# One small operand's maximum through TensorE, and its two loads behind the first weight chunk

**Profile.** One profiled execution on the slowest core, in us unless ns is written; L12 is line 12 of the kernel. 1 busy time (PEld: TensorE's weight loads), 2 busy tenths in 40 slices (PEclk: granted clock), 3 DMA queues, 4 the chain that ended last, 5 costly groups with the idle time before them and its releaser, 6 DMA issues.

```text
span 1597.7 us, 23470 instructions
## 1 busy us (share of the span) xinstructions
PE 1586.9 (99%) x8876; PEld 812.6 (51%) x8876; DVE 1029.2 (64%) x2023; ACT 377.9 (24%) x482; POOL 111.1 (7%) x138
## 2 busy tenths in 40 slices
PE   8999999999999999999999999999999999999998
PEld 6545555555555555555455555555555555555554
DVE  7897766666756566665667666657565666665641
ACT  3772222121222122222122121212221212121210
POOL 1100000000000000000000000000000000000000
PEclk9999999999999999999999999999999999999999
DMA  9523112221122221122221122211222211222211
GB/s 396 189 110 130 53 63 92 92 92 54 60 71 92 92 92 52 53 79 92 92 87 43 54 92 92 92 62 57 65 92 92 92 53 54 77 92 92 66 53 40
DMA packets 32965, 139.39 MB, mean 87 GB/s; under 512 B 4144, under 2 KB 6448, under 8 KB 27824
## 3 DMA queue, kind: packets, MB, share of 16 engines
q1 hardware_dynamic: 27904, 121.69, 20.8%
q0 software_dynamic: 4464, 16.25, 4.3%
q10 hardware_dynamic: 576, 1.16, 0.2%
HBM read 103.36 MB, written 35.73 MB: 87 GB/s over the span
## 4 chain that ended last, share of the span: by engine, by line
PE 94%; DVE 4%; ACT 1%; issue 1%; DMA 0%; DVEq 0%; ACTq 0%
PE out_ps L1013 27%; PE out_ps L1019 27%; PE out_ps L1015 27%; PE conv_ps L993 10%; PE out_ps L1073 2%; DVE wst L714 1%; DVE wbound L696 1%; ACT wst L507 0%; PE t_ps L1006 0%; DMA xsp<-in_g 0%; PE t_ps L1008 0%; ACT out_ps L497 0%; DVE yt_mem L670 0%; DVE amax L599 0%; DVE asel L734 0%
## 5 line engine op out<-in xcount | busy, mean ns | idle before, releaser
L1013 PE MATMUL out_ps<-wst,yt_mem 128*128 128x512 f16 x1984 | 588.9, 378 | 1.0 <-DVE yy_mem L724 0.8
L1015 PE MATMUL out_ps<-wst,yt_mem 128*128 128x512 f16 x1984 | 589.3, 378 | 0.0
L1019 PE MATMUL out_ps<-wst,yt_mem 128*128 128x512 f16 x1984 | 588.7, 378 | 0.0
L678 DVE SCALAR_TENSOR_TENSOR yy_mem<-yy_mem,yb 128x256 f32<-128x256 f32 x240 | 105.6, 481 | 363.2 <-ACT yy_mem L444 363.2
L1015 PEld LDWEIGHTS out_ps<-wst,yt_mem 128*128 128x128 f16 x1984 | 192.3, 97 | 235.4
L1019 PEld LDWEIGHTS out_ps<-wst,yt_mem 128*128 128x128 f16 x1984 | 158.5, 97 | 175.6
L1013 PEld LDWEIGHTS out_ps<-wst,yt_mem 128*128 128x128 f16 x1984 | 160.5, 97 | 155.3 <-issue 1.2
L662 DVE SCALAR_TENSOR_TENSOR xsp<-yy_mem,scl,xsp 128x1024 f16<-128x1024 f32 x120 | 153.8, 1282 | 96.0 <-ACT xsp L437 96.0
L444 ACT ACTIVATE yy_mem<-conv_ps,es 128x512 f32<-128x512 f32 x120 | 82.5, 688 | 545.1 <-PE conv_ps L993 545.1
L437 ACT ACTIVATE xsp<-yy_mem,scl 128x1024 f16<-128x1024 f32 x120 | 137.8, 1148 | 281.5 <-DVE yy_mem L658 281.5
L993 PE MATMUL conv_ps<-xsp,g_sp 128*128 128x256 f16 x1440 | 176.6, 272 | 0.0
(11 more groups left out here) (111 smaller groups left out, 823.3 us busy)
## 6 DMA issues: line engine op xcount, KB each, us to landing
xq<-in_xq SPq DMA_DIRECT2D x32, 1026.5 KB, 6.7
wst<-in_xr SPq DMA_DIRECT2D x62, 512.0 KB, 4.0
out<-wst SPq DMA_DIRECT2D x62, 512.0 KB, 2.7
wst<-in_wt SPq DMA_DIRECT2D x8, 2048.0 KB, 32.6
b_rows_table<-bst SPq DMA_DIRECT2D x1, 1536.0 KB, 6.9
bst<-b_parts_scratch SPq DMA_DIRECT2D x18, 64.0 KB, 2.6
xsp<-in_g SPq DMA_DIRECT2D x1, 768.0 KB, 5.2
b_parts_scratch<-bst SPq DMA_DIRECT2D x1, 588.0 KB, 15.7
```

The costliest lines, as they stand in the source:

```text
L678: link(nc.vector.scalar_tensor_tensor(ys[:, i * PAIRS:(i + 1) * PAIRS], yt32[:, 0:PAIRS], b, yt32[:, PAIRS:J], ALU.add, op))
L1013: nc.tensor.matmul(out_ps[:, c, :], yh, w_part(c, k, 0), start=(k == 0), stop=False)
L1015: nc.tensor.matmul(out_ps[:, c, :], yh, w_part(c, k, 1), start=False, stop=False)
L1019: nc.tensor.matmul(out_ps[:, c, :], yl, w_part(c, k, 0), start=False, stop=False)
```

**Timings so far.**

| what | value |
|---|---|
| median of 3 runs | 1600.39 us (1599.13 to 1600.75) |
| profiled execution | 1599.46 us, span 1597.7 us |
| PE (TensorE matmul) busy | 1586.9 us, 99% |
| DVE (VectorE) busy | 1029.2 us, 64% |
| ACT (ScalarE) busy | 377.9 us, 24% |
| POOL (GpSimd) busy | 111.1 us, 7% |
| mean DMA rate over the span | 87 GB/s |
| mean DMA rate, first 60 us | 358 GB/s |

**Reference program.**

```python
c = conv1d(x, cond_weight, groups=4, pad=4) + (cond @ c_weight.T)[:, :, None] + cond_bias
y = einsum('bsd,od->bso', c, ffn_weight) + ffn_bias        # 2048 x 2048
A, B = lora_A[adapter_of_sample], lora_B[adapter_of_sample]  # 3 adapters of rank 16
out = x + y + where(use_lora, (c @ A.T) @ B.T, 0)
```

**Modification.** The two loads of raw A and raw B are issued on SyncE's queue behind weight chunk 0 and not on ScalarE's. A's maximum over the partitions goes by TensorE (diagonal, matmul by ones, reduction) and not by GpSimd. VectorE's work on A (its maximum, the scale, the low half) moves from between the transposes of sample 0 to between the low halves of weight chunk 0, and ScalarE's high half of A goes behind the high half of unit 3. The matmul that spreads A's maximum stands ahead of the raw convolution of sample 1, and the later spreads are counted one higher.

```diff
@@ -232,12 +232,13 @@
 
         LOOP0, LOOP1 = 2, N - 2
 
-        X_PMAX = 3
-
-
-        SPREAD_W = [1, 3, 4, 5]
+        X_PMAX = 2
+
+
+        SPREAD_A = 3
+        SPREAD_W = [1, 4, 5, 6]
         SPREAD_X1 = 2
-        SPREAD_X3 = 6
+        SPREAD_X3 = 7
         X3_AT = 18
 
         def sums(j):
@@ -290,6 +291,8 @@
             load_x(0, 0)
             load_w(0, 0)
             load_w(0, 1)
+            sp.dma_start(a_raw, la_d).then_inc(s_araw, 16)
+            sp.dma_start(b_raw, lb_d).then_inc(s_braw, 16)
             load_x(1, 1)
             for j in range(1, CHUNKS):
                 load_w(j, 0)
@@ -377,7 +380,6 @@
 
             col(GX)
             all_max(cmax[:, 1, :], cmax[:, 0, :])
-            col(AX_)
 
             pool.wait_ge(s_braw, 16)
             nc.gpsimd.tensor_copy(b_part[:, 0, :], b_raw).then_inc(pool_chain, 1)
@@ -425,8 +427,6 @@
         def _(act):
             act.dma_start(pack, pack_d).then_inc(s_pack, 16)
             act.dma_start(starts[:], starts_d).then_inc(s_starts, 16)
-            act.dma_start(a_raw, la_d).then_inc(s_araw, 16)
-            act.dma_start(b_raw, lb_d).then_inc(s_braw, 16)
 
             def high_x(n, par, g):
                 act.wait_ge(c_ready, 4 * (n - 2) + g + 1)
@@ -517,14 +517,15 @@
                                  scale=scl[:, GX:GX + 1]).then_inc(gh_ready, 1)
             scale_y(0, 0, 1)
             scale_y(0, 0, 2)
-            act.wait_ge(as_ready, 1)
-            nc.scalar.activation(a_sp[:, :, 0, :], a_raw.rearrange("p (k r) -> p k r", r=AR), ACT.Identity,
-                                 scale=scl[:, AX_:AX_ + 1]).then_inc(ah_ready, 1)
             scale_y(0, 0, 3)
             for i in range(sums(1)):
                 bound_w(0, i)
             for u in range(UNITS_C - 2):
                 high_w(u)
+                if u == 3:
+                    act.wait_ge(as_ready, 1)
+                    nc.scalar.activation(a_sp[:, :, 0, :], a_raw.rearrange("p (k r) -> p k r", r=AR), ACT.Identity,
+                                         scale=scl[:, AX_:AX_ + 1]).then_inc(ah_ready, 1)
 
             act.wait_ge(sc_ready, 1)
             scale_y(1, 1, 0)
@@ -830,24 +831,15 @@
             nc.vector.scalar_tensor_tensor(row_i[:], lmask[:, 2, :], pack[:, ROWSTEP_O + 2:ROWSTEP_O + 3], row_f[:],
                                            ALU.mult, ALU.add).then_inc(rows_ready, 1)
 
-            dve.wait_ge(s_araw, 16)
-            nc.vector.tensor_reduce(pmax[:, AX_:AX_ + 1], a_raw, AX.X, ALU.max,
-                                    apply_absolute_value=True).then_inc(pmax_ready, 1)
             transpose_y(0, 1)
             dve.wait_ge(gh_ready, 1)
             nc.vector.scalar_tensor_tensor(g_sp[:, 1, 2:4].rearrange("p c g m -> p c (g m)"), g_mix, g_half[:, 0:1],
                                            g_sp[:, 0, 2:4].rearrange("p c g m -> p c (g m)"), ALU.mult, ALU.subtract)
-            dve.wait_ge(amax_ready, 3)
-            scale_of(AX_, 1).then_inc(as_ready, 1)
             transpose_y(0, 2)
             nc.vector.scalar_tensor_tensor(g_sp[:, 1, 0:2].rearrange("p c g m -> p c (g m)"), g_raw[:, 0:SHIFTS:2],
                                            scl[:, GX:GX + 1], g_sp[:, 0, 0:2].rearrange("p c g m -> p c (g m)"),
                                            ALU.mult, ALU.subtract).then_inc(gl_ready, 1)
             transpose_y(0, 3)
-            dve.wait_ge(ah_ready, 1)
-            nc.vector.scalar_tensor_tensor(a_sp[:, :, 1, :], a_raw.rearrange("p (k r) -> p k r", r=AR),
-                                           scl[:, AX_:AX_ + 1], a_sp[:, :, 0, :], ALU.mult,
-                                           ALU.subtract).then_inc(al_ready, 1)
             for i in range(MAX_U[0]):
                 w_max(0, i)
             x_max(1, 1)
@@ -857,8 +849,19 @@
             low_w(0)
             low_w(1)
             x_scales(1, 1, 2)
-            for u in range(2, UNITS_C):
+            dve.wait_ge(s_araw, 16)
+            link(nc.vector.tensor_reduce(pmax[:, AX_:AX_ + 1], a_raw, AX.X, ALU.max, apply_absolute_value=True))
+            spread(AX_)
+            low_w(2)
+            gather_max(AX_, SPREAD_A)
+            scale_of(AX_, 1).then_inc(as_ready, 1)
+            for u in range(3, UNITS_C):
                 low_w(u)
+                if u == 4:
+                    dve.wait_ge(ah_ready, 1)
+                    nc.vector.scalar_tensor_tensor(a_sp[:, :, 1, :], a_raw.rearrange("p (k r) -> p k r", r=AR),
+                                                   scl[:, AX_:AX_ + 1], a_sp[:, :, 0, :], ALU.mult,
+                                                   ALU.subtract).then_inc(al_ready, 1)
                 if u >= 4:
                     w_max(1, u - 4)
 
@@ -1101,8 +1104,8 @@
                 lora(n, [2, 3])
 
             conv_raw(0)
+            pe.wait_ge(pool_init, 1)
             pe.wait_ge(yt_ready, 4)
-            pe.wait_ge(pool_init, 1)
             dense_first(0, {9: SPREAD_W[0], 12: SPREAD_X1})
             pe.wait_ge(s_araw, 16)
             for k in range(KT):
@@ -1110,6 +1113,7 @@
                                         stop=(k == KT - 1))
             last.then_inc(t_done, 1)
             pe.wait_ge(wsum_ready, sums(1))
+            spread_max(SPREAD_A)
             conv_raw(1)
             dense_first(1, {10: SPREAD_W[1]})
             pe.wait_ge(wsum_ready, sums(2))
```

**Effect.** The kernel needs nearly the same time, 0.2% more.

The changed kernel takes 1603.61 us (median of 16 runs, 1602.26 to 1605.53), the kernel before 1600.40 us (16 runs beside them, 1599.13 to 1601.62). The ratio is 1.002 with a 95% interval of 1.0013 to 1.0027: 3.2 us slower, between 2.1 and 4.3 us.

The account below looks back on a forecast made before the run. VectorE's order was taken to set the pace beside TensorE in the start phase. Added 3.4 us less 0.35 gave 3.0, less up to 0.8 given back left +2.2: 1602.4 us, range 1599.6 to 1604.4.

Parts of the forecast that it names:

- Only the start phase can move the end, and VectorE paces it: From about 97 us TensorE always has work the change leaves alone; between 21 and 97 us its 1.1 and 0.8 us waits are for VectorE.
- 3.4 us are added there: On VectorE, between 39.56 us and sample 1's transposes at 51.47 us: A's moved work with semaphore waits adds about 3.4 us.
- 0.35 us earlier at the first weight maximum, as the dense products start 0.3 us earlier: Ahead of chunk 0: with A's work removed, dense products start some 0.3 us earlier, W's first maximum is spread about 0.35 us earlier.
- Up to 0.8 us may be given back at the end of the start phase: At the end of the start phase: the old wait for the evacuation may close, returning up to 0.8 us.
- TensorE must wait about 1.5 us for A's diagonal: Ahead of sample 1's raw convolution: TensorE waits about 1.5 us, then again for the spread of W's second maximum.
- The strongest way to the other side: Convolution operands arrive 1 us earlier; VectorE's short operations at 35 to 39 us lose their delay, worth 3 us; end 1598.5 us.

**Why the prediction was right, and where its steps missed.**

**The main cause.** The change puts VectorE's work on operand A (the maximum with its diagonal, the reduction with the scale, the low half) into a stretch of VectorE that sets the pace of the start phase: between the scales of sample 1 and the transposes of sample 1. That stretch takes 11.91 us in the kernel before and 15.62 us in the changed one. Behind the transposes nothing differs: in the traces of all eight kernels of this study, 45.88 to 45.90 us pass from there to the first split matmul (the first float16 products of sample 1), and 1500.3 us from that to the end. Adding one more maximum (0.95 us) at the new place lengthened the stretch by 0.99 us and the kernel by 1.0 us; moving A's low half alone, in the kernel before, lengthened it by 0.93 us and the kernel by 0.6 us, which the times alone do not set clear of zero.

**Only the start phase can move the end, and VectorE paces it: right.** All eight traces take 1500.3 us behind the first split matmul. The time forecast, 1602.4 us, lies 1.2 us under the measured 1603.6, and 0.2 us under its own sum (1600.4 + 2.2 = 1602.6). The measured ratio of 1.002 lies on the border between the two classes "within 0.2%", to which it gave 0.70, and "slower by over 0.2%", with 0.24.

**"3.4 us are added there": a little small.** The stretch grew by 3.71 us. The maximum and diagonal (1.18), the reduction and scale (0.83) and the low half (0.93) were in the sum; they came to 2.94 us, 0.5 less than the 3.4 set down for them. Missing was ScalarE. Its high half of A sits in front of the high half of weight unit 4 and itself waits for A's scale, so that VectorE waits 0.92 us for unit 4. That the two misses nearly cancel is luck. The four give 3.86 us; the 0.15 us between that and 3.71 lie in the three weight low halves of this place, which followed each other a little more closely. That these four are the pieces is read from one trace; of them only the maximum and the low half were tried by themselves.

**"0.35 us earlier at the first weight maximum, as the dense products start 0.3 us earlier": the size was right, the reason was not.** Only one trace of a kernel with all of A's work moved has the full clock up to there, that of the kernel with A's maximum on GpSimd. In it VectorE read that maximum 20.85 us after the first convolution's start (29.38 - 8.53), against 21.23 in the kernel before: 0.38 us. But the dense products began 12.63 us after that start, against 12.58: not earlier. What came earlier, by 0.93 us, is the diagonal that VectorE writes, and TensorE took it up as soon as its nine k steps were done; in the kernel before it was finished only 0.06 us ahead of its matmul. So the agreement of the number is in part luck. A further 0.16 to 0.59 us came off between that point and the end of the scales in every other trace, with only the low half moved too; VectorE works beside GpSimd there, and that part was not forecast; its cause is not shown.

**"Up to 0.8 us may be given back at the end of the start phase", taken in full for the likeliest case: this step failed.** TensorE's wait for the evacuation of sample 0 is 0.78 us before and 0.79 us after. It hangs on the same chain of VectorE as the delay, so both sides of it moved together, and nothing closed. With 3.71 added, 0.38 and 0.43 saved and nothing given back, the sum is 2.9 us; the times say 3.2, with 2.1 to 4.3 as the interval. Without the 0.8 us the forecast would have been 3.0.

**"TensorE must wait about 1.5 us for A's diagonal": the wait came, at 0.86 us, and does not set the time.** It even brought a cost that was not foreseen: the clock fell to half as it began, and the raw convolution of sample 1 took 13.20 us instead of 10.62. But TensorE had time there. In the kernel before it waits for VectorE at the second and the third weight maximum, 0.34 and 0.79 us; in the changed kernel's trace it no longer waits at the second (where the prediction had it wait) and 0.50 us at the third, so the half clock used up much of that room and the split matmuls came no later for it. With the loads alone put back, where the same convolution took 11.72 us, the two waits were 0.93 and 0.78 us and the kernel no faster. With the spread matmul put inside the convolution, the clock stayed at 1.00, the wait for A's diagonal was gone, and the kernel took 1604.6 us, no less than the changed one; TensorE then waited 2.12 us for ScalarE inside the convolution and 2.11 us at the second weight maximum.

**The strongest way to the other side** had two parts, and neither came. The input of the first convolution did not arrive earlier: with the loads on the new queue it started at 8.53, 8.55, 8.62 and 9.64 us, on the old one at 8.61, 8.74, 8.82 and 9.41. With the loads alone put back, the kernel took 1603.95 us, no better than the changed one. And VectorE's operations beside GpSimd's work on B did not lose their delay as a whole. Of the three slow short ones in the kernel before (1.69, 0.69 and 1.64 us) the changed kernel has 0.47 and 1.53 us left, the latter on two columns, where the same form took 0.17 us in the kernel before; but two weight low halves there took 3.90 us together instead of 2.48. The Trainium skill (GPSIMD Engine Reference, Specifications) says that GpSimd shares its SBUF interfaces with VectorE, with contention for VectorE's two-port modes or two SBUF inputs. The low halves read two tensors from SBUF, and this trace agrees for them, though two that lay partly beside GpSimd's work in another trace took 2.48 us; the short one on two columns reads one, and no run here shows whether that rule covers it.

**What to carry to other kernels.**

Before work is moved off a crowded place, look at what the new place is: an engine that is 64% busy over the span may have no gap at all in the stretch that counts, and there each microsecond put in is a microsecond at the end. Count the second engine too: an operation that waits for a new result holds up all that stands behind it in its engine's order. And compare two traces by marks (the first and the last instruction of a stage) before comparing their spans; here the spans differ by 6.0 us, of which 3.3 lie in the stages that the change lengthened.

**What the runs showed of the hardware.**

**TensorE's clock fell to half at some short waits and not at others.** Behind idle times of 2.48 and 2.31 us ahead of the first raw convolution the granted clock was 0.50, and the convolution took 13.30 and 13.56 us; behind 1.39 to 1.54 us the clock fell in four of the experiments' traces, and it took 12.30 us in each; behind 1.41 us in a fifth and 1.24 us in the kernel before it kept the full clock and took 10.9 to 11.0 us. The length of the wait alone does not decide it: at waits of 0.72 and 0.86 us ahead of the raw convolution of sample 1 the clock fell, and in the kernel with the spread matmul inside that convolution it stayed at 1.00 behind 2.12 and 2.11 us. Nor does the fall have to come behind the wait: with the wait of 0.86 us, from 42.44 us on, the granted clock is 1.00 up to 42.4 us and 0.50 from there, right at the end of A's small raw products (3.67 us of matmuls with 48 columns), and at some starts it fell only after the convolution had begun. The spread of the times of one kernel goes with it: of 38 runs of the kernel before beside the experiments, the twelve with a mean granted clock of 1.0 took 1599.1 to 1599.5 us and the four with 0.996 took 1601.3 to 1601.6. The changed kernel took 1602.4 and 1602.7 us in its two runs at 1.0, so the change costs 3 us at full clock too. The Trainium skill (TensorE: Matmul & The Clock Gate, What's actually happening) names these two levels and says that the moment of the change varies from run to run; the traces agree.

**GpSimd started some operations many microseconds late.** Its first subtraction for B came 11.0 to 12.2 us after the conversion before it in all eight traces, with no releaser in the profile; the next conversion and subtraction followed each other at once. Where a maximum over the partitions was put behind the subtractions it came 9.34 and 8.64 us after them, and cost the kernel about 6 us. In the kernel before, where the same maximum follows two others of its kind, it started at 16.66 us, right behind VectorE's part of it (15.62 us, 0.95 us long). The Trainium skill (GPSIMD Engine Reference, Instruction dispatch) gives about 6 us for the first call of a freshly loaded GpSimd routine, so an estimate by that page would make the last two gaps some 3 us shorter; whether they are such a load, no run here shows.
